# The second product of an MLP as three fp16 matmuls in place of one fp32 matmul

### Which function is being tuned?

```python
y = _layer_norm(x, norm2_g, norm2_b)
h = y @ fc1_w.T + fc1_b          # 128 -> 1024
a, gate = jnp.split(h, 2, axis=-1)
h = jax.nn.silu(gate) * a        # 512
y = h @ fc2_w.T + fc2_b          # 512 -> 128
return x + y
```

### What does the change do?

`hid` is split in `hh` (fp16, by ScalarE) and `hl` (the fp16 rest, by GpSimd); the weights are split once, ahead of the stage; each block's product is three fp16 matmuls. On TensorE each block's second product is put later among the others. The weights are scaled up by 64 instead of down, so the identity of the residual is scaled and the result scaled back.

```diff
@@ mlp_pool
+            def low_of_h(b, k):
+
+                pool.wait_ge(hh_done, b * HBLK + k + 1)
+                wait(pool, h_used, b * HBLK + k - 1)
+                pool.tensor_tensor(hl[:, k % 2, :], hid[:, k % 2, :], hh[:, k % 2, :], ALU.subtract).then_inc(hl_done, 1)
+
             def body(c, u):
+                if in_range(c, 1):
+                    low_of_h(c - 1, 0)
                 if in_range(c, 0):
                     rstd_of(c, u)
+                if in_range(c, 1):
+                    low_of_h(c - 1, 1)
                 if in_range(c, -1):
                     low_of_a(c + 1, 1 - u)
+                if in_range(c, 1):
+                    low_of_h(c - 1, 2)
                 if in_range(c, 0):
                     low_of_y(c, u)
+                if in_range(c, 1):
+                    low_of_h(c - 1, 3)
                 if in_range(c, -1):
                     residual(c + 1, 1 - u)
...
                 if left == 0:
                     residual(1, 1)
+                    pool.wait_ge(fc2_w_hi, 1)
+                    pool.tensor_tensor(fc2_w16[:, 1], fc2_ws[:], fc2_w16[:, 0], ALU.subtract).then_inc(fc2_w_lo, 1)
@@ mlp_pe
             def fc2(b, k):
                 if k == 0:
                     wait(pe, x2_done, b)
-                pe.wait_ge(h_done, b * HBLK + k + 1)
-                pe.matmul(ps[:, OUT_BANK, :], fc2_ws[:, k, :], hid[:, k % 2, :], start=(k == 0), stop=False,
-                          skip_group_check=True).then_inc(h_used, 1)
+                pe.wait_ge(hh_done, b * HBLK + k + 1)
+                for n, (ws, h) in enumerate(((0, hh), (1, hh), (0, hl))):
+                    if n == 2:
+                        pe.wait_ge(hl_done, b * HBLK + k + 1)
+                    last = pe.matmul(ps[:, OUT_BANK, :], fc2_w16[:, ws, k, :], h[:, k % 2, :],
+                                     start=(k == 0 and n == 0), stop=False, skip_group_check=True)
+                last.then_inc(h_used, 1)
...
                     for k in range(HBLK):
                         fc1(c - 1, v, k)
-                        if 1 <= k < HBLK - 1:
-                            fc2(c - 1, k - 1)
+                        if k == 2:
+                            fc2(c - 1, 0)
                 if in_range(c, -1):
                     turn_a_waits(c + 1)
                 if in_range(c, 1):
-                    fc2(c - 1, HBLK - 2)
+                    fc2(c - 1, 1)
                 if in_range(c, -1):
                     turn_a(v)
+                if in_range(c, 1):
+                    fc2(c - 1, HBLK - 2)
                 if in_range(c, 0):
                     turn_y(c, u)
                 if in_range(c, 1):
                     fc2(c - 1, HBLK - 1)
 
                     for k in range(TPC):
-                        last = pe.matmul(ps[:, OUT_BANK, 128 * k:128 * k + 128], x1[:, v, k, :], ident[:],
+                        last = pe.matmul(ps[:, OUT_BANK, 128 * k:128 * k + 128], x1[:, v, k, :], ident_s[:],
                                          start=False, stop=True, skip_group_check=True)
@@ mlp_dve, hidden
-                wait(dve, h_used, b * HBLK + k - 1)
+                wait(dve, hl_done, b * HBLK + k - 1)
@@ mlp_act
+            def high_of_h(b, k):
+
+                act.wait_ge(h_done, b * HBLK + k + 1)
+                wait(act, h_used, b * HBLK + k - 1)
+                act.activation(hh[:, k % 2, :], hid[:, k % 2, :], ACT.Copy).then_inc(hh_done, 1)
...
-                                   ACT.Identity, bias=cols[:, 0:1], scale=1.0).then_inc(x2_done, 1)
+                                   ACT.Identity, bias=cols[:, 0:1], scale=1.0 / (WSCALE * WSCALE)).then_inc(x2_done, 1)
                 if in_range(c, 1):
                     gate(c - 1, 0)
                     gate(c - 1, 1)
+                    high_of_h(c - 1, 0)
+                    gate(c - 1, 2)
+                    high_of_h(c - 1, 1)
                 if in_range(c, -1):
                     high_of_a(c + 1, 1 - u)
                 if in_range(c, 1):
-                    gate(c - 1, 2)
+                    gate(c - 1, 3)
+                    high_of_h(c - 1, 2)
                 if in_range(c, 0):
                     high_of_y(c, u)
                 if in_range(c, 1):
-                    gate(c - 1, 3)
+                    high_of_h(c - 1, 3)
```

More of the change, by code:

```diff
@@ L83, in build @@
         fc2_ws = sb("fc2_ws", [128, HBLK, DIM])
+        fc2_w16 = sb("fc2_w16", [128, 2, HBLK, DIM], F16)
+        ident_s = sb("ident_s", [128, 128])
         cols = sb("cols", [128, 4])
@@ L155, in build @@
         fc1_w_lo = sem("fc1_w_lo")
-        fc2_w_ready = sem("fc2_w_ready")
+        fc2_w_scaled = sem("fc2_w_scaled")
+        fc2_w_hi = sem("fc2_w_hi")
+        fc2_w_lo = sem("fc2_w_lo")
+        ident_scaled = sem("ident_scaled")
         ln_stats = sem("ln_stats")
@@ L222, in build @@
         h_done = sem("h_done")
+        hh_done = sem("hh_done")
+        hl_done = sem("hl_done")
         h_used = sem("h_used")
@@ L553, in early @@
                     act.activation(fc2_ws[:].rearrange("p k d -> p (k d)"), fc2_w[:].rearrange("p k d -> p (k d)"),
-                                   ACT.Copy, scale=1.0 / WSCALE).then_inc(fc2_w_ready, 1)
+                                   ACT.Copy, scale=WSCALE).then_inc(fc2_w_scaled, 1)
+                if left == 0:
+                    act.wait_ge(fc2_w_scaled, 1)
+                    act.activation(fc2_w16[:, 0].rearrange("p k d -> p (k d)"),
+                                   fc2_ws[:].rearrange("p k d -> p (k d)"), ACT.Copy).then_inc(fc2_w_hi, 1)
+                    act.activation(ident_s[:], ident[:], ACT.Copy, scale=WSCALE * WSCALE).then_inc(ident_scaled, 1)
             return body, early
@@ L1097, in build @@
         hid = sb("hid", [128, 2, CHUNK])
+        hh = sb("hh", [128, 2, CHUNK], F16)
+        hl = sb("hl", [128, 2, CHUNK], F16)
         f_rows = sb("f_rows", [128, 2, NB], F16)
@@ L1121, in _ @@
             pe.wait_ge(fc1_w_lo, 1)
-            pe.wait_ge(fc2_w_ready, 1)
+            pe.wait_ge(fc2_w_lo, 1)
+            pe.wait_ge(ident_scaled, 1)
             pe.wait_ge(fc1_b_ready, 2)
```

### What did one profiled run look like?

The page is one execution under the profiler, slowest core; times in us unless marked ns, Lnnn a source line. Parts: engine busy times, 40 slices in busy tenths (PEclk is TensorE's granted clock), DMA queues, the critical chain, the costliest instruction groups (busy, mean ns, idle before and its releaser), DMA issues. The chain is left out here.

```text
span 457.5 us, 11279 instructions
## 1 busy us (share of the span) xinstructions
PE 380.5 (83%) x4148; PEld 202.0 (44%) x4148; DVE 352.0 (77%) x830; ACT 271.0 (59%) x424; POOL 254.5 (56%) x303
## 2 busy tenths in 40 slices
PE   0448699999999999882997999999688897989684
PEld 0224465565665666562454555554233242342231
DVE  7977578889888888865545666652889989899896
ACT  2532867787787778781422333333687858768460
POOL 7775657677777868667392444420005747747510
PEclk9999889999999999995897999999769999999999
DMA  8300001010110100100000000000000000010011
GB/s 293 111 14 18 19 26 30 25 29 23 29 29 23 32 26 26 32 6 0 0 2 2 1 0 0 1 2 0 0 0 1 0 23 26 0 47 0 0 47 47
DMA packets 10951, 11.32 MB, mean 25 GB/s; under 512 B 3591, under 2 KB 8488, under 8 KB 10792
## 3 DMA queue, kind: packets, MB, share of 16 engines
q1 hardware_dynamic: 9680, 9.45, 6.6%
q10 hardware_dynamic: 1240, 1.46, 0.9%
HBM read 4.61 MB, written 2.10 MB: 15 GB/s over the span
## 5 line engine op out<-in xcount | busy, mean ns | idle before, releaser
L1203 POOL TENSOR_TENSOR el<-e,eh 128x1024 f16<-128x1024 f32 x24 | 51.0, 2125 | 56.0 <-DVE eh L1408 56.0
L1082 POOL TENSOR_TENSOR p_lo<-e_buf,p_hi 128x1024 f16<-128x1024 f32 x32 | 68.2, 2131 | 5.3 <-ACT p_hi L922 3.7
L1477 ACT ACTIVATE e_sum<-ps,mq 128x1024 f16<-128x1024 f32 x32 | 35.6, 1114 | 19.0 <-DVE mq L1379 19.0
L314 PE MATMUL ps<-y_t,fc_w 128*128 128x512 f16 x192 | 46.6, 387 | 0.0
L978 ACT ACTIVATE e_buf<-ps 128x1024 f32<-128x1024 f32 x32 | 32.7, 1023 | 18.1 <-PE ps L716 18.1
L886 DVE TENSOR_REDUCE ps<-ps 128x16 f32<-128x1024 f32 x32 | 39.4, 1232 | 5.2 <-PE ps L704 4.4
L695 PE MATMUL ps<-mask,identb 128*128 (+1 forms) x128 | 40.3, 398 | 3.1 <-DMA k_t<-qk_t 2.9
L1249 PE MATMUL ps<-eh,val 128*128 128x512 f16 x128 | 33.1, 381 | 10.9 <-POOL el L1203 7.5
L1074 POOL TENSOR_TENSOR rot<-ta,tb 128x256 f32<-128x256 f32 x32 | 23.3, 728 | 33.5 <-DVE tb L867 33.4
L322 PE MATMUL ps<-hid,fc_ws 128*128 128x512 f32 x64 | 36.2, 648 | 5.3 <-DVE hid L413 5.2
L1418 DVE TENSOR_REDUCE mx<-ps 128x1 f32<-128x1024 f32 x32 | 38.8, 1212 | 0.0
(11 more groups left out here) (154 smaller groups left out, 941.9 us busy)
## 6 DMA issues: line engine op xcount, KB each, us to landing
k_t<-qk_t SPq DMA_DIRECT2D x128, 32.0 KB, 1.8
x_all<-in_x SPq DMA_DIRECT2D x8, 256.0 KB, 5.5
out<-ob SPq DMA_DIRECT2D x8, 256.0 KB, 2.0
mask_f<-in_mask ACTq DMA_DIRECT2D x1, 1024.0 KB, 8.3
fc_w<-in_fc_w SPq DMA_DIRECT2D x1, 512.0 KB, 9.4
fc_w<-in_fc_w SPq DMA_DIRECT2D x1, 256.0 KB, 9.0
qkv_w<-in_qkv_w ACTq DMA_DIRECT2D x1, 192.0 KB
proj_w<-in_proj_w ACTq DMA_DIRECT2D x1, 64.0 KB
```

The source lines that it names most:

```text
L314: last = pe.matmul(ps[:, bank, :], fc1_w16[:, ws, 128 * block_:128 * block_ + 128], y_t[:, v, ys, :], start=(n == 0), stop=(n == 2))
L1082: pool.tensor_tensor(p_lo[:, u], e_buf[:, u], p_hi[:, u], ALU.subtract).then_inc(plo_done, 1)
L1203: eng.tensor_tensor(el[:, key % H_BUFS, :], e4[:, key % E_BUFS, :], eh[:, key % H_BUFS, :], ALU.subtract).then_inc(el_done, 1)
L1477: act.activation(e_sum[:, m % 2, :], two(s_bank(m - 1, cur)), ACT.Exp, bias=mq[:, m - 1:m], scale=1.0, accum_out=den[:, v, m - 1:m]).then_ ...
```

### What were the times without the change?

| what | value |
|---|---|
| time, median of 3 | 461.11 us (460.42 to 462.19) |
| the profiled execution | 459.28 us, span 457.5 us |
| busy over the span | PE 83%, DVE 77%, ACT 59%, POOL 56% |
| MLP stage, first project to last residual matmul | about 217 to 318 us |
| busy in 275 to 300 us | PE 24.55, DVE 17.02, ACT 9.62, POOL 10.16 us |
| granted TensorE clock there | 1.00 |
| one body, from one L242 (276.99 us) to the next (288.95 us) | 11.96 us |
| L413, `hid`, mean of one | 746 ns |

### What did the forecast say?

TensorE bounds the kernel before; after the change the new chain makes TensorE wait. Seven bodies add 24 us, the last 0.7, memsets about 2, a lower clock 2: about +29 us, 490 us, 8 times in 10 between 480 and 503.

### Did it help?

New time over old: 1.0718, so slower.

| | time, median | ratio to the kernel before |
|---|---|---|
| kernel before | 461.12 us (6 runs, 460.14 to 462.19) | 1 |
| changed kernel | 493.86 us (6 runs, 492.42 to 495.66) | 1.0718 (95% interval 1.0693 to 1.0743) |

The profiled execution of the changed kernel took 492.71 us with a span of 490.9 us, 33.4 us more than the span before. First the head of its page and the groups that answer to the change: span, busy time by engine, then line, engine, operation, tiles, count | busy us, mean ns of one | idle time before it and what ended that.

What follows compares the result with a forecast made beforehand.

Steps and rivals of the forecast that it cites:

- TensorE gains by the fp16 form: Second product on TensorE: three fp16 matmuls take about 0.65 us where the fp32 pair held it about 0.96 us.
- The strongest way to the other side: GpSimd and ScalarE keep up, TensorE stays the bound, eight bodies give back about 1.5 us each: 449 us; faster: 0.06.
- The new chain: From one second Silu through ScalarE, GpSimd and VectorE to the next: about 15.4 us a body, 3.4 more in seven bodies.
- GpSimd takes the first low half before the rstd operations: GpSimd's queue in each body: the first low half, 1.15 us, stands in the chain ahead of the 1.76 us rstd chain.
- A lower clock costs 2 us: TensorE, with gaps in its work, may be granted a lower clock; put at 2 us for the whole kernel.
- The second body: One of seven bodies with the 3.4 us longer chain; GpSimd's memsets, following a later residual, add about 2 us.
- The last body: The eighth body, which has no yn, was to add about 0.7 us.

### Why the prediction came out as it did

Main cause: the low halves of the gated values, computed on GpSimd, stand in its queue among the layer norm's operations, and TensorE waits for them and for what they delay. Without them (and without their matmul) the kernel took 463.53 us, 1.0078 of before, where the changed kernel took 493.86 us, 1.0718 of before. The forecast was 490 us, between 480 and 503; direction, mechanism and range held, while several terms of the sum were off and partly made up for each other, so that 490 came so near is in part luck.

- **TensorE gains by the fp16 form, about 0.31 us a block.** Held in kind. With the three matmuls alone, without the work of splitting the values, the first block of a body held TensorE 0.65 us instead of 0.96, and the kernel took 454.49 us, 0.9877 of before. Over the four blocks the gain was less: TensorE's busy time in a steady body fell from about 11.8 us to about 10.9, by 0.9 and not by 1.2. The strongest way to the other side, 449 us with TensorE the bound throughout, counted 1.5 us a body, with a wait of 0.4 us in it; the trace before has waits of 0.18 to 0.35 us, and even without the split four steady bodies became shorter by 0.66 to 0.81 us only, with TensorE still waiting about 0.3 to 0.4 us for the low half of y.
- **The new chain (high half on ScalarE, low half on GpSimd, rstd operations, yn, third block, then three GpSimd operations in a row) makes a body 15.4 us where 11.96 stood.** Held nearly. With matmuls to no use in TensorE's waits, which kept its clock at 1.00, a body took 15.79 us. The price of one high half (0.63 us forecast, 0.62 measured) and of one low half (1.15 us, both) held. The term that missed is yn, the normalising on VectorE, put at 2.04 us; it took 2.77, with two GpSimd operations beside it where before there was one. The rest of the chain came out about 0.3 us shorter than forecast.
- **GpSimd takes the first low half before the rstd operations, so it lengthens the chain.** Held: with the four rstd operations put ahead of it, and nothing else changed, the kernel took 482.1 us, 1.0494 of before. The 11 us worked out for that from the earlier start of the chain agree with the 10 to 12 measured, but not for that reason alone: in the body read, 0.8 us came from the earlier chain (yn grew from 2.77 to 3.65 us and ate half of the head start) and about 1.25 from the part behind it, where the clock was 1.00. And 22 us of loss stayed, so the place of this one operation is a part of the cost and not the whole.
- **A lower clock costs 2 us.** Mis-sized: with matmuls to no use put into TensorE's waits the kernel took 487.98 us, 6 us less (5 by the ratios). Over bodies 3 to 7 the trace has 84.17 us in the changed kernel (254.31 to 338.48) and 77.92 with the waits filled (254.96 to 332.88), 6.25 us apart. In bodies 3 to 6 TensorE waits 2.21 us for the low half of the attention output, then the granted clock is 0.54 over 7.5 us, between the two levels and close to 1.2 GHz, and the residual matmuls, on the path, take 1.62 to 1.74 us instead of 1.05. The Trainium skill, "TensorE: Matmul & The Clock Gate", section "What's actually happening", says that the array's clock is gated down to 1.2 GHz unless recent activity holds it at 2.4; the two runs agree with that direction (0.54 there with the waits, 1.00 with them filled). The first body had the same wait and kept its clock, and why is open.
- **The second body pays 3.4 us and about 2 more for the memsets.** Mis-sized the other way: it grew by 2.30 us only. The memsets did begin later, 1.00 us behind the residual matmuls (235.31 us) instead of 0.65 us ahead of them (229.93), a shift of 1.65 us. What missed is the 3.4: this body was already 17.70 us long before, when the layer norm's operations stood behind the same memsets, TensorE waited 3.42 us for a gated block, and its granted clock fell to 0.67 and 0.53 up to the residual matmuls. In the changed kernel it was back at 1.00 for the last 5.6 us.
- **The last body adds 0.7 us.** It added 1.55 us; its first matmuls ran at the lower clock left by the body ahead (1.92 us instead of 1.05 for the residual ones), and with TensorE's waits filled this body took 10.43 us instead of 11.44.

Summed: 28.7 us were forecast, 32.8 us were measured between the last residual matmuls of both traces. The clock (5 to 6 instead of 2) and yn (0.7 us a body) were too low, the second body (2.30 instead of 5.4) too high.

### What carries over to other kernels?

Before moving work to a half-idle engine, write down its queue in order and ask which operations of the critical chain will stand behind the new ones: here GpSimd was busy 10.16 of 25 us and TensorE still came to wait for it in every body. A cheaper product is worth only what the operands' preparation leaves; cost the preparation as a chain through the engines, handoff by handoff, not as busy time. And when a tight loop gets waits on TensorE, put a price on the clock in every body, here about 1.25 us, not once.

### What did the runs show of the hardware?

VectorE's four yn operations (the normalising of the layer norm) take longer with each GpSimd operation that runs beside them: 1.12 us with none (the last body before), 1.92 to 2.05 with one, 2.77 with two, 3.65 with three, about 0.85 us for each GpSimd operation of 1.15 us. The Trainium skill, "SBUF — State Buffer", section "Who interferes with whom", says that a VectorE `tensor_scalar` can run in a mode that needs the ports it shares with GpSimd, and that whichever comes second then waits for the other to end. The rows agree in kind, and the stretch goes with how long GpSimd works beside them: one operation of 2.12 us (the split of the first product's weights, before) made it 2.89 us. And fifteen matmuls to no use, put into TensorE's waits, shortened a body from 17.1 to 15.8 us.
